# Decoder layer on one core: transposes, value products and projections share one pool of four PSUM banks

### What is the reference?

```python
def _L0_attn_ref(x, qkv_w, qkv_b, out_w, out_b):        # x is (16, 100, 256)
    q, k, v = jnp.split(x @ qkv_w + qkv_b, 3, axis=-1)  # then to 16 heads of 16
    q = apply_rotary(q); k = apply_rotary(k)
    weights = jax.nn.softmax(jnp.einsum('bhqd,bhkd->bhqk', q, k) * SCALE, axis=-1)
    attn = jnp.einsum('bhqk,bhkd->bhqd', weights, v)
    return attn.transpose(0, 2, 1, 3).reshape(B, T, D) @ out_w + out_b
...
    Q = jnp.einsum('bsd,hdk->bhsk', queries, WQ) + bQ[None, :, None, :]
    K = jnp.einsum('btd,hdk->bhtk', keys, WK) + bK[None, :, None, :]
    V = jnp.einsum('btd,hdv->bhtv', values, WV) + bV[None, :, None, :]
    scores = jnp.einsum('bhsk,bhtk->bhst', Q, K) / math.sqrt(Q.shape[-1])
    attn = jax.nn.softmax(jnp.where(allowed, scores, NEG), axis=-1)
    heads = jnp.einsum('bhst,bhtv->bhsv', attn, V)
    return heads.transpose(0, 2, 1, 3).reshape(Bq, Sq, -1) @ WO + bO
...
x = _layernorm(x + _L0_attn_ref(x, ...))
x = _layernorm(x + _L0_xattn_ref(x, ctx_1024, ctx_1024, ...))
x = _layernorm(x + _L0_ffn_ref(x, ...))                 # top-1 of 14 experts, F = 512, gelu
```

### Which lines change?

Transposes, value products and the two early second-layer products of the experts (`turn`, `pv`, `fc2`) join the steps that take banks from the pool, and the pool has four banks. `banks_in_turn` goes through the list once: each step gets the bank that was freed longest ago in the list, and waits for the step that freed it. The list is the same. The banks of the experts' outputs and of the count follow from those of `fc2`.

```diff
--- before.py
+++ after.py
@@ -258,6 +258,8 @@
 PROJECTIONS = ("xT", "qk", "v", "qkT", "cT", "K", "out", "yT", "V", "Q", "wo", "rT", "logits", "rank", "vb", "wr_sum", "seal", "rows", "b1T")
 PIECES = {"qk": (0, 1), "v": (0, 1), "out": (2,), "K": (3, 4), "V": (5, 6), "wo": (9, 10), "vb": (9, 10)}
 EITHER = ("qkT_out", "yT_out", "K_out", "Q_out", "rT_out", "V_out")
+FREE_BANKS = 4
+IN_FREE_BANKS = PROJECTIONS + ("turn", "pv", "fc2")
 
 
 def size(t):
@@ -321,13 +323,17 @@
         return ("place",) + step[1:]
     if kind in ("out", "wo"):
         return ("added", "s" if kind == "out" else "x", step[1])
+    if kind == "turn":
+        return ("copy",) + step[1:]
+    if kind == "pv":
+        return ("o_lo",) + step[1:]
     return (kind + "_out",) + step[1:]
 
 
 def plain(step):
 
 
-    return (step[0][:-2],) + step[1:] if step[0][:-2] in EITHER else step
+    return (step[0][:-2],) + step[1:] if step[0][:-2] in EITHER + ("copy",) else step
 
 
 def banks_in_turn(plan, count):
@@ -338,11 +344,13 @@
     for place, step in enumerate(plan):
         if plain(step) in held:
             free.append((place, held.pop(plain(step)), step))
-        if step[0] in PROJECTIONS:
+        if step[0] in IN_FREE_BANKS:
             free.sort(key=lambda f: f[0])
             _, p, last = free.pop(0)
             bank_of[step], held_by[step] = p, last
             held[taker(step)] = p
+    last = {step[0] + str(step[1]): p for step, p in bank_of.items() if step[0] == "fc2"}
+    assert last["fc20"] != last["fc21"]
     return bank_of, held_by
 
 
@@ -407,7 +415,7 @@
     ctx_mean = nc.dram_tensor("ctx_mean", [B, T, D], F32, kind="Internal").ap()
     rows = nc.dram_tensor("expert_rows", [(NE + 1) * CAP, ROW], F32, kind="Internal").ap()
 
-    bank_of, bank_held_by = banks_in_turn(PLAN, 2)
+    bank_of, bank_held_by = banks_in_turn(PLAN, FREE_BANKS)
     pairs = [pair for s in PLAN if s[0] == "scores" for pair in scored(s)]
     pair_place = {pair: k for k, pair in enumerate(pairs)}
     units = [pair + (u,) for pair in pairs for u in range(2)]
@@ -563,7 +571,9 @@
             fix_a, fix_b = fix[:, 0, :], fix[:, 1, :]
 
             ones_row = rot[0:1, 0:TT]
-            sc_bank, pt_bank, pv_bank, pj_bank = bank[0:4], bank[4], bank[5], bank[6:8]
+            sc_bank, pj_bank = bank[0:4], bank[4:4 + FREE_BANKS]
+            y_banks = [pj_bank[bank_of["fc2", n]] for n in range(SEALED)]
+            count_bank = next(b for b in pj_bank if b not in y_banks)
 
 
             ident_in = sem("ident_in")
@@ -658,6 +668,19 @@
                 for kind, s in weights_lo.items():
                     if (kind, k) in s.place:
                         return s.at((kind, k))
+
+            def pv_bank_of(step):
+
+                return pj_bank[bank_of[("pv",) + step[1:]]]
+
+            def wait_for_bank(wait, step):
+
+
+                last = bank_held_by[step]
+                if last:
+                    for s in (*taken_by.values(), *copied.values(), o_low):
+                        if last in s.place:
+                            wait(*s.at(last))
 
             def keys_of(b):
                 for kind, s in keys_ready.items():
@@ -1111,7 +1134,7 @@
                         wait(*turned.at(("turn",) + unit))
                         if k >= SLOTS:
                             wait(*pv_done.at(product(units[k - SLOTS])))
-                        copied[kind].mark(act.copy(probsT[:, k % SLOTS, :], pt_bank[0:T, 0:UW]), step)
+                        copied[kind].mark(act.copy(probsT[:, k % SLOTS, :], pj_bank[bank_of[("turn",) + unit]][0:T, 0:UW]), step)
                     elif kind == "o_hi":
                         _, side, b, c = step
 
@@ -1122,9 +1145,9 @@
                             wait(*projected.at(("out" if side == "s" else "wo", tile_under(b))))
                         for to, t in parts_in_ring(T * b, T, QT):
                             if side == "s":
-                                i = act.copy(oS[0][:, :, to], pv_bank[:, 0:2 * T].rearrange("p (q t) -> p q t", q=2)[:, :, t])
+                                i = act.copy(oS[0][:, :, to], pv_bank_of(step)[:, 0:2 * T].rearrange("p (q t) -> p q t", q=2)[:, :, t])
                             else:
-                                i = act.copy(oX[0][:, c * UH:(c + 1) * UH, to], pv_bank[:, 0:UW].rearrange("p (m t) -> p m t", m=UH)[:, :, t])
+                                i = act.copy(oX[0][:, c * UH:(c + 1) * UH, to], pv_bank_of(step)[:, 0:UW].rearrange("p (m t) -> p m t", m=UH)[:, :, t])
                         o_high.mark(i, step)
                         if side == "s" and c == 1 and 2 <= b <= CAP // P + 1:
                             empty(b - 2)
@@ -1251,17 +1274,17 @@
                         wait(*turned.at(("turn",) + unit))
                         if k >= SLOTS:
                             wait(*pv_done.at(product(units[k - SLOTS])))
-                        copied[kind].mark(dve.tensor_copy(probsT[:, k % SLOTS, :], pt_bank[0:T, 0:UW]), step)
+                        copied[kind].mark(dve.tensor_copy(probsT[:, k % SLOTS, :], pj_bank[bank_of[("turn",) + unit]][0:T, 0:UW]), step)
                     elif kind == "o_lo":
                         _, side, b, c = step
                         wait(*o_high.at(("o_hi",) + step[1:]))
                         for to, t in parts_in_ring(T * b, T, QT):
                             if side == "s":
-                                i = dve.tensor_tensor(oS[1][:, :, to], pv_bank[:, 0:2 * T].rearrange("p (q t) -> p q t", q=2)[:, :, t],
+                                i = dve.tensor_tensor(oS[1][:, :, to], pv_bank_of(step)[:, 0:2 * T].rearrange("p (q t) -> p q t", q=2)[:, :, t],
                                                       oS[0][:, :, to].bitcast(F32), ALU.subtract)
                             else:
                                 m = slice(c * UH, (c + 1) * UH)
-                                i = dve.tensor_tensor(oX[1][:, m, to], pv_bank[:, 0:UW].rearrange("p (m t) -> p m t", m=UH)[:, :, t],
+                                i = dve.tensor_tensor(oX[1][:, m, to], pv_bank_of(step)[:, 0:UW].rearrange("p (m t) -> p m t", m=UH)[:, :, t],
                                                       oX[0][:, m, to].bitcast(F32), ALU.subtract)
                         o_low.mark(i, step)
                     elif kind == "V_out_v":
@@ -1448,12 +1471,7 @@
                         wait(*split(piece))
                     if kind in PROJECTIONS:
                         ps = pj_bank[bank_of[step]]
-                        last = bank_held_by[step]
-                        if last:
-
-                            for s in taken_by.values():
-                                if last in s.place:
-                                    wait(*s.at(last))
+                        wait_for_bank(wait, step)
                     if kind in ("xT", "cT", "yT", "rT"):
                         wait(ident_in, 16)
                         w = size(n)
@@ -1549,9 +1567,9 @@
                     elif kind == "fc2":
 
                         wait(gelu_ready, n + 1)
-                        wait(*(copy_of(units[-1]), o_low.at(("o_lo",) + product(pairs[-1])[1:]))[n])
+                        wait_for_bank(wait, step)
                         for f in range(F // P):
-                            i = pe.matmul((pt_bank, pv_bank)[n][:, 0:D], sealed_hT[n][:, f, :], held_w2[n][:, f, :], start=(f == 0), stop=(f == F // P - 1))
+                            i = pe.matmul(y_banks[n][:, 0:D], sealed_hT[n][:, f, :], held_w2[n][:, f, :], start=(f == 0), stop=(f == F // P - 1))
                         i.then_inc(fc2_ready, 1)
                     elif kind == "insert":
 
@@ -1652,10 +1670,10 @@
                         unit = step[1:]
                         k = unit_place[unit]
                         wait(*probs_ready.at(("norm",) + unit))
-                        if k:
-                            wait(*copy_of(units[k - 1]))
+                        wait_for_bank(wait, step)
+                        ps = pj_bank[bank_of[step]]
                         for h in range(UH):
-                            i = pe.transpose(pt_bank[0:T, h * T:(h + 1) * T], probs[:, k % SLOTS, h * T:(h + 1) * T], ident[0:T, 0:T])
+                            i = pe.transpose(ps[0:T, h * T:(h + 1) * T], probs[:, k % SLOTS, h * T:(h + 1) * T], ident[0:T, 0:T])
                         turned.mark(i, step)
                     elif kind == "pv":
                         _, side, b, c = step
@@ -1665,8 +1683,8 @@
                         for pair in mine:
                             for u in range(2):
                                 wait(*copy_of(pair + (u,)))
-                        if p:
-                            wait(*o_low.at(("o_lo",) + product(pairs[p - 1])[1:]))
+                        wait_for_bank(wait, step)
+                        pv_bank = pj_bank[bank_of[step]]
                         wait(*(taken(("v", b)) if side == "s" else values_there(b, c)))
```

(7 more changed lines are left out.)

### What does the profiler show before the change?

The page is one execution under the profiler, slowest core; times in us unless marked ns, Lnnn a source line. Parts: engine busy times, 40 slices in busy tenths (PEclk is TensorE's granted clock), DMA queues, the critical chain, the costliest instruction groups (busy, mean ns, idle before and its releaser), DMA issues. The chain is left out here.

```text
span 486.8 us, 12730 instructions
## 1 busy us (share of the span) xinstructions
PE 455.1 (93%) x4467; PEld 393.7 (81%) x4467; DVE 343.7 (71%) x967; ACT 309.3 (64%) x1407; POOL 217.8 (45%) x300
## 2 busy tenths in 40 slices
PE   5768899999999999999999999999999999999991
PEld 3656688888878888898878988888889888899980
DVE  2888878967797767985688597686474566666553
ACT  3448767887679867787387766676762874333340
POOL 1247944354335542732364426656132444255442
PEclk9979999999999999999999999999999999999997
DMA  6771253651331405524253214151012793699910
GB/s 197 169 183 24 62 196 128 222 184 44 119 119 29 173 18 185 190 72 173 89 157 130 76 32 180 53 181 49 31 40 58 237 365 141 195 377 371 373 55 18
DMA packets 43548, 69.32 MB, mean 142 GB/s; under 512 B 12289, under 2 KB 33782, under 8 KB 42765
## 3 DMA queue, kind: packets, MB, share of 16 engines
q1 hardware_dynamic: 40084, 39.30, 25.9%
q10 hardware_dynamic: 930, 25.83, 14.4%
q0 software_dynamic: 2464, 3.31, 2.2%
HBM read 58.57 MB, written 29.77 MB: 181 GB/s over the span
## 5 line engine op out<-in xcount | busy, mean ns | idle before, releaser
L1105 ACT ACTIVATE probs<-bank,neg_max 100x100 f32<-100x100 f32 x512 | 169.8, 369 | 20.9 <-DVE neg_max L1242 17.4
L997 POOL TENSOR_TENSOR probs<-probs,row_inv 100x400 f32<-100x400 f32 x128 | 113.7, 903 | 153.6 <-DVE row_inv L1247 153.5
L1105 ACT ACTIVATION_READ_ACCUMULATOR probs<-bank,neg_max 100x1 f32 x512 | 118.4, 231 | 0.0
L1242 DVE TENSOR_REDUCE neg_max<-bank 100x4 f32<-100x400 f32 x128 | 69.0, 563 | 14.2 <-PE bank L1624 8.5
L1658 PE MATMUL bank<-ident,probs 100*100 100x100 f32 x512 | 66.6, 252 | 1.9 <-POOL probs L997 1.0
L1658 PEld LDWEIGHTS bank<-ident,probs 100*100 100x100 f32 x512 | 50.2, 128 | 12.3 <-issue 2.8
L1114 ACT COPY probsT<-bank 100x400 f32<-100x400 f32 x62 | 31.1, 501 | 33.4 <-PE bank L1658 32.1
L1515 PE MATMUL bank<-yT,W_Q 128*128 128x250 f32 (+1 forms) x224 | 49.3, 363 | 0.0
L1254 DVE COPY probsT<-bank 100x400 f32<-100x400 f32 x66 | 37.5, 568 | 16.0 <-PE bank L1658 14.7
L1430 PE MATMUL bank<-cT_h,W_K 128*128 128x250 f32 (+1 forms) x224 | 44.6, 286 | 0.6 <-DVE cT_l L1178 0.6
L1515 PEld LDWEIGHTS bank<-yT,W_Q 128*128 128x128 f32 x224 | 38.8, 190 | 4.1 <-issue 0.3
(11 more groups left out here) (195 smaller groups left out, 954.1 us busy)
## 6 DMA issues: line engine op xcount, KB each, us to landing
expert_rows<-c_empty ACTq DMA_DIRECT2D x13, 1935.0 KB, 8.8
w<-in_L_ffn_w_dram SPq DMA_DIRECT2D x36, 512.0 KB, 9.7
vX<-v_tile SPq DMA_DIRECT2D x14, 200.0 KB
vX<-v_tile SPq DMA_DIRECT2D x12, 150.0 KB
xs<-in_x_dram SPq DMA_DIRECT2D x12, 125.0 KB
vX<-v_tile SPq DMA_DIRECT2D x12, 100.0 KB
kX<-in_L_xattn_WK_dram SPq DMA_DIRECT2D x2, 512.0 KB, 5.8
qX<-in_L_xattn_WV_dram SPq DMA_DIRECT2D x2, 512.0 KB, 6.1
```

Source lines behind the costliest of these rows:

```text
L997: probs_ready.mark(pool.tensor_tensor(v, v, r, ALU.mult), step)
L1105: i = act.activation(probs[:, k % SLOTS, w], sc_bank[p % 2 * 2 + u][0:T, w], ACT.Exp, bias=neg_max[:, k % SLOTS, h:h + 1], accum_out=row_s ...
L1242: max_ready.mark(dve.tensor_reduce(neg_max[:, k % SLOTS, :], src, AX_X, ALU.max, negate=True), step)
```

### How long did it take before?

| | us |
|---|---|
| median of 3 | 490.06 |
| lowest, highest | 488.43, 490.28 |
| profiled execution: time, span | 488.63, 486.8 |
| TensorE matmuls busy (share of the span) | 455.1 (93%) |
| VectorE busy | 343.7 (71%) |
| ScalarE busy | 309.3 (64%) |
| GpSimd busy | 217.8 (45%) |
| granted clock of TensorE, mean of the span | 0.987 |

### What did the forecast say?

TensorE's own work in list order was taken as the bound; 490.06 us less 1.2 us gained from 30 to 60 us, and near nothing behind it, gave 488.9 us, range 485.8 to 491.6 us.

### What happened to the run time?

The kernel now needs 0.68% more time.

| | before | after |
|---|---|---|
| median, us (6 runs each, side by side) | 490.17 | 493.18 |
| lowest, highest | 488.43, 492.31 | 491.98, 495.05 |
| ratio | | 1.0068, 95% interval 1.0043 to 1.0094 |
| profiled execution's span | 486.8 | 491.3 |

The account below looks back on a forecast made before the run.

Parts of the forecast that it names:

- What bounds the kernel: From first transposes of probabilities to last value product, TensorE's own work in list order; 3.7 us idle only from 30 to 60 us.
- A gain of 1.2 us between 30 and 60 us: In the stage from 30 to 60 us, fewer bank waits of TensorE were to save 1.2 us.
- 2.4 us of bank waits: Idle before TensorE's matmuls: 0.5 and 0.3 us for copies of probabilities, at most 1.0 for v_tile, 0.6 for qk's copy.
- Near nothing: Behind the stage from 30 to 60 us, the change was to gain near nothing; experts' tail has same work on other banks.
- a wait may be turned into one for another step: Among TensorE's bank waits, some would go and some become waits for another step; no size of its own.
- The strongest way to the other side: Transposes behind a projection's late taker on VectorE: one in six of 128 sets waits 0.25 us more, 5.3 us, giving 495.4 us.
- Slower by over 0.5%: Whole kernel's time more than 0.5% above before; chance 0.16, against 0.52 for within 0.5% and 0.32 for faster.

### Why was the prediction wrong?

The cause of the loss: in four places the pool gave TensorE a bank that was free in the order of the list and not yet in time, and TensorE, which is the bound there, stood still for it. Two sets of transposes of cross-attention waited for ScalarE to take a Q and a V projection out of their bank, and two projections (qk of tile 8, the first K of group 3) waited for VectorE to take out a Q and a v projection. The four places moved everything behind them by 1.17, 0.83, 0.76 and 0.67 us, together 3.4 us up to the end of the list; the medians, 490.17 and 493.18 us, differ by 3.0 us. With only five picks of the pool altered, so that each of these steps (and one more that was late by 0.2 us) got a bank already read out, and with all 406 steps that use the pool still sharing its four banks, the kernel took 489.84 us, against 490.74 us for the kernel before beside it (ratio 0.9973). So it is these picks and not the sharing. Point by point:

- What bounds the kernel: said to be TensorE in the order of the list behind 60 us. Right, and it is why each bank wait reaches the end of the list nearly whole. The Trainium skill says the same of the order ("TensorE: Matmul & The Clock Gate", Part 2: matmuls stay in program order, only weight loads are pulled ahead), and the traces agree: all 4467 matmul records come in the same order in both kernels, and up to the end of the list it is the list's.
- A gain of 1.2 us between 30 and 60 us, from 2.4 us of bank waits: 0.0 us came, or 0.4 us if one counts from the first transposes, which began 0.4 us later in the changed kernel's trace; at 103.00 us both kernels stood at the same step. The waits were misplaced: only 1.1 of the 2.4 us lie in that stage (0.24 and 0.33 us for copies of probabilities, 0.53 us for a projection behind v_tile). The 0.24 and the 0.53 us went; the 0.33 us stayed, since the pool gave those transposes the bank of the copy just before again, and 0.15 us for a new holder came in. Larger ones, ahead of 30 us, were left out: the 3.9 us before the qk projection of tile 2, put down to VectorE's kX, were the wait for a projection's bank too, and so were 0.7 us of a context tile behind the copy of qkT. These two went. But VectorE bounds that stage (26.77 of 30 us busy), and TensorE met it one step on, with 2.19 us of wait for rot, and then GpSimd, with 2.01 us for its probabilities.
- "Near nothing" behind 60 us: this is the step that failed; 3.4 us were lost there. The prediction saw that a wait may be turned into one for another step, and gave that no term of its own. It read the waits that the old banks caused and not the ones that the new banks would. The loss could have been read ahead: set against the times of the kernel before, the steps that read the banks out under the new order are done 1.03, 0.78, 0.71, 0.53 and 0.19 us after the step that wants the bank starts, 3.2 us together, and 490.06 + 3.2 is 493.3 us, where 493.18 us was measured. (Two more, late by 0.68 and 0.14 us, stand right behind the fourth and the first and were covered by them but for 0.12 us of idle time. That it comes out so near is in part luck: each of the four waits moved TensorE by 0.05 to 0.14 us more than this working gives, and the 0.4 us of the early stage goes against it.)
- The strongest way to the other side was named in kind, transposes that stand behind a projection read out late on VectorE, at 495.4 us. Its size was a guess at a rate, one in six of the transposes by 0.25 us. In truth 2 of 128 sets of transposes and two projections waited, by 0.5 to 1.0 us of visible idle time, and both of these transposes waited for ScalarE. Slower by over 0.5%, which is what came, was given a chance of 0.16; the working with the new holders, above, would have made it the likeliest case.
- What was disputed in the pool: with a bank kept for the transposes the kernel took 490.31 us and with one kept for the value products 494.37 us. So under the rule of the bank freed longest ago the loss comes with the transposes in the pool and not with the value products; with the five picks altered the transposes share without loss too. Two of the four late picks are theirs; the other two are projections', whose turn of banks changed when the 128 sets of transposes joined the queue.
- That two engines might slow one another down in a shared bank was not needed to explain anything. The Trainium skill ("PSUM — Partial Sum Buffer", PSUM bank collisions raise a hardware error) has it that the hardware does not arbitrate or stall between engines on a bank, so that a kernel must keep them apart by semaphores. No run here lets two engines meet in a bank, so that rule is not tried; what the traces show is that nothing that ran grew longer (TensorE busy 454.6 us for 455.1, VectorE's copy of probabilities 567 ns for 568) and that the loss stands as waits.

What stays open: why the kernel with the five picks is 0.27% below the one before (interval 0.07% to 0.46%). From its first transposes to the end of the list its trace has 410.9 us where the kernel before has 410.8 us, so the gain doesn't show there, and the part behind the list is 1.0 us longer in it. One trace of each can't tell.

### What carries over to other kernels?

A pool of buffers handed out by the order of a list is only as good as the list's order is that of time; the step that reads a buffer out may stand early in the list, but it can't be done before the step that fills it, and "freed longest ago" can then pick just that buffer. Before merging pools, list for each step which step will free its buffer, and subtract the end of that one in the old trace from the start of the step that will want it: every negative difference on the bounding engine is a cost, and here their sum gave the loss within 0.2 us. Where the profile puts a wait down to a tile which the waiting instruction doesn't read, look for a wait for the buffer: the 3.9 us behind kX was one. Its removal is worth little while another engine is the bound of that stage.

### What did the runs show of the hardware?

The time from the recorded end of the step that read the bank out to TensorE's next start on it was the same behind VectorE and behind ScalarE. A projection began 0.05 to 0.06 us on in most cases: behind VectorE in the changed kernel (185.33 + 0.86 = 186.19 to 186.25 us)

```profile
185.33 0.86 DVE L1196 TENSOR_SCALAR qX<-bank,q_bias_scaled 128x250 f32<-128x250 f32 x2 [1.98 <-PE bank L1533]
```

```profile
186.25 0.73 PE L1453 MATMUL bank<-W_self,xT_h 128*125 128x512 f32 x2 [0.61 <-DVE qX L1196]
```

and behind ScalarE in the kernel that keeps one of the four banks for the transposes (112.03 + 0.58 = 112.61 to 112.66 us).

```profile
112.03 0.58 ACT L1112 COPY v_tile<-bank 125x512 f32<-125x512 f32 x1 [1.72 <-DMA vX<-v_tile]
```

```profile
112.66 0.90 PE L1538 MATMUL bank<-yT,W_Q 128*128 128x250 f32 x3 [0.48 <-ACT v_tile L1112]
```

Transposes of probabilities began 0.14 to 0.15 us on, behind ScalarE's qX (103.41 + 0.83 = 104.24 to 104.39 us, changed kernel) as behind VectorE (51.26 + 0.67 = 51.93 to 52.07 us, changed kernel). But the first V projection took 0.15 us behind VectorE's kX as well (31.13 + 0.46 = 31.59 to 31.74 us, with a bank kept for the transposes), so the kind of work alone does not decide it. What does was not tried.

```profile
51.26 0.67 DVE L1187 COPY qkT<-bank 128x500 f32<-128x500 f32 x1
```

A wait cost more than its idle time: 1.01, 0.61, 0.54 and 0.60 us idle moved TensorE by 1.17, 0.83, 0.76 and 0.67 us, as the recorded end of a matmul lies behind the start of the next one where nothing waits. At the first of the four places, in the kernel before, the Q projection is recorded from 101.41 us for 1.96 us, to 103.37 us, and the transposes behind it start at 103.21 us, 0.16 us earlier; at the others the overlap was 0.22, 0.22 and 0.06 us.
